# Second attention and its feed-forward: paced loads, small bias parts, first norms and scales inside the last passes

## The diff under test

- Loads of context tiles of the first pass: tile k is issued once `k - 2` first sums are done; the ternary weights' inputs come in eight parts among the loads of pass 1; sizes, rounding and signs of the weights move from passes 0 and 1 to passes 2 and 3.
- The first bias is loaded as 128 x 8 instead of being broadcast to 128 x 1024, split into a high and a low part in that shape, written to DRAM and read back as three rows. The `memset` of `ialT` goes, since the product reads three rows alone.
- The norms ahead of the feed-forward are made for four groups of 8 tiles instead of 8, 16 and 8; the first eight row maxima stand in pass 3, the first scales in `group(NR)`.
- TensorE's first up product no longer waits for the last attention tiles; the first turn of h does.
- Rounded h has four buffers instead of two; the last four roundings stand in one step.

```diff
+                sp.dma_start(b1c[:, :], b1.rearrange("(p c) -> p c", c=F // P)).then_inc(b1_moved, 16)
                 for k in range(R):
+                    after(sp, x2_half, k - 2)
                     load(0, k)
-                sp.dma_start(b1b[:, :], b1.partition_broadcast(P)).then_inc(b_in, 16)
+                sp.wait_ge(b3_made, 2)
+                sp.dma_start(b1_rows.rearrange("r (p c) -> p r c", c=F // P), bhl[:, :, :].bitcast(F32)).then_inc(b1_moved, 16)
                 sp.dma_start(b2b[:, :], b2.partition_broadcast(P)).then_inc(b_in, 16)
-                for n, w in enumerate((w1, w2)):
-                    sp.dma_start(wst[:, n, :], w.rearrange("p c w -> p (c w)")).then_inc(w_in[n], 16)
                 for i in range(1, NR):
                     for k in range(R):
                         load(i, k)
+                        if i == 1:
+                            load_w(k // 4, k % 4)
+                        if i == 2 and k == 0:
+                            sp.wait_ge(b1_moved, 32)
+                            sp.dma_start(b3[0:2, :].bitcast(F32), b1_rows[:, :]).then_inc(b1_moved, 16)
+                            sp.dma_start(b3[2:3, :].bitcast(F32), b1_rows[0:1, :]).then_inc(b1_moved, 16)
...
-        NORMED = ((0, R), (R, T - R), (T - R, T))
+        NORMED = tuple((t, t + R) for t in range(0, T, R))
...
-                                chain = early if i == NR - 1 else middle
+                                chain = normed[1] if i == NR - 1 else normed[2]
...
-                        if i == 0 and k == R - 1:
-                            b1_parts()
...
+                        if i == NR - 2:
+                            advance(normed[0], 2)
+                        if i == NR - 1:
+                            advance(normed[0], NORM_N)
+                            largest_x(k)
+                        if i == NR and k < Q:
+                            advance(first_x, 2)
...
                 def b1_parts():
-                    v.tensor_tensor(row[:, :], ident[:, 0:1], ident[:, 2:3], ALU.add).then_inc(b3_made, 1)
-                    dve.wait_ge(b_in, 32)
-                    v.tensor_copy(bh[:, :], b1b[:, :]).then_inc(b3_made, 1)
...
-                    v.tensor_tensor(bl[:, :], b1b[:, :], bh[:, :].bitcast(F32), ALU.subtract).then_inc(b3_made, 1)
...
-                    v.tensor_scalar(bl[:, :], bl[:, :], ident[:, 1:2], None, ALU.mult).then_inc(b3_made, 1)
...
-                    v.scalar_tensor_tensor(out=b3[:, :], in0=bh[:, :].bitcast(F32), scalar=row[:, 0:1], in1=bl[:, :],
-                                           op0=ALU.mult, op1=ALU.add).then_inc(b3_made, 1)
+                    dve.wait_ge(b1_moved, 16)
+                    v.tensor_copy(bhl[:, 0, :], b1c[:, :]).then_inc(b3_made, 1)
+                    dve.wait_ge(b3_made, 1)
+                    v.tensor_tensor(bhl[:, 1, :], b1c[:, :], bhl[:, 0, :].bitcast(F32), ALU.subtract).then_inc(b3_made, 1)
...
                 front(0, 0)
                 advance(norms(0, 0), LINKS)
+                b1_parts()
                 front(0, 1)
...
-                v.memset(ialT[:, :, :].bitcast(F32), 0.0).then_inc(bt_set, 1)
...
-                for t in range(R):
-                    largest_x(t)
-                advance(scale_x(0), L1)
...
-                    if 0 <= s - 5 < T:
-                        round_h(s - 5)
+                    for t in ([s - 5] if 0 <= s - 5 < T - Q else range(T - Q, T) if s == T + 1 else ()):
+                        round_h(t)
```

## What the kernel has to compute

```python
def _L1_xattn_ref(query, key, value, mask):
    e = jnp.einsum('bid,bjd->bij', query, key) * scale
    e = e - (1.0 - mask[:, :, None]) * NEG_BIG
    return jnp.einsum('bij,bjd->bid', jax.nn.softmax(e, axis=-1), value)

def bitlinear(x, w, b):            # both norms and both roundings
    xn = rmsnorm(x)                # then 127 / max|xn| per row, rounded
    xq = activation_quant(xn)
    wq = weight_quant(w)           # ternary, by the mean of |w|
    return jnp.einsum('bsi,oi->bso', xq, wq) + b

x = x + _L0_ffn_ref(_layernorm(x), w12, w3, gate_w)     # eight experts, two per row
x = x + _L1_xattn_ref(_layernorm(x), ctx, ctx, mask)
x = x + bitlinear(gelu(bitlinear(_layernorm(x), w1, b1)), w2, b2)   # 256 -> 1024 -> 256
```

## Where the time went without the edit

| | before |
|---|---|
| time, median of 3 runs | 724.7 us (722.53 to 725.42) |
| profiled execution: time / span | 727.75 us / 726.0 us |
| busy: TensorE | 567.4 us (78%) |
| busy: VectorE | 526.7 us (73%) |
| busy: ScalarE | 368.7 us (51%) |
| busy: GpSimd | 359.5 us (50%) |
| DMA | 74.80 MB, mean 103 GB/s |

### One profiled run, no edit

One profiled execution on the slowest core, in us unless ns is written; L12 is line 12 of the kernel. 1 busy time (PEld: TensorE's weight loads), 2 busy tenths in 40 slices (PEclk: granted clock), 3 DMA queues, 4 the chain that ended last, 5 costly groups with the idle time before them and its releaser, 6 DMA issues. The chain is left out here.

```text
span 726.0 us, 17427 instructions
## 1 busy us (share of the span) xinstructions
PE 567.4 (78%) x5923; PEld 492.0 (68%) x5923; DVE 526.7 (73%) x1494; ACT 368.7 (51%) x715; POOL 359.5 (50%) x387
## 2 busy tenths in 40 slices
PE   4788864009999999999999999506667747899996
PEld 4677754009999999999999999504445523565665
DVE  6987975606866666766656656239989896999997
ACT  2499752002433433443443443205676528999994
POOL 1015376749999999996000000177773225544441
PEclk9786855558999999999999999955768977999999
DMA  5997242412222222223222222294665200011112
GB/s 197 367 372 281 74 153 80 159 58 53 60 68 67 61 67 67 61 67 67 60 68 67 60 72 63 78 333 122 178 187 147 66 1 0 16 38 37 37 38 73
DMA packets 77588, 74.80 MB, mean 103 GB/s; under 512 B 44480, under 2 KB 67904, under 8 KB 76224
## 3 DMA queue, kind: packets, MB, share of 16 engines
q1 hardware_dynamic: 71360, 56.92, 25.2%
q0 software_dynamic: 6144, 16.79, 7.2%
HBM read 40.51 MB, written 23.86 MB: 89 GB/s over the span
## 5 line engine op out<-in xcount | busy, mean ns | idle before, releaser
L903 PE MATMUL banks<-z_turned,w_of_block 128*128 128x128 f16 x3408 | 205.0, 221 | 36.9 <-DMA z_turned<-z_rows 36.9
L903 PEld LDWEIGHTS banks<-z_turned,w_of_block 128*128 128x128 f16 x3408 | 193.1, 99 | 40.0 <-DVE w_of_block L976 37.0
L1150 POOL DMA_INDIRECT expert_rows_in<-expert_rows,places_of_rows x64 | 63.9, 998 | 147.5 <-POOLq L837 128.5
L984 DVE SCALAR_TENSOR_TENSOR hidden_T<-banks,blk_inv,silu_T 128x512 f32<-128x512 f32 x71 | 53.3, 751 | 102.9 <-PE banks L903 102.8
L976 DVE COPY w_of_block<-w_parts 128x4096 f16 x71 | 94.1, 1327 | 24.4 <-issue 24.4
L405 POOL DMA_INDIRECT z_rows<-z_parts,places_in_regions x64 | 62.8, 981 | 87.2 <-DVE places_in_regions L711 68.9
L949 ACT ACTIVATE hidden_T_high<-hidden_T 128x512 fp32r<-128x512 f32 x71 | 45.0, 633 | 110.2 <-DVE hidden_T L984 110.2
L916 PE MATMUL banks<-w_low,hidden_T_high 128*128 x284 | 86.0, 303 | 1.3 <-DVE hidden_T_low L990 1.3
L942 ACT ACTIVATE silu_T<-banks,blk_inv 128x512 f32<-128x512 f32 x71 | 48.8, 688 | 72.3 <-PE banks L903 72.3
L916 PE MATMUL banks<-w_high,hidden_T_low 128*128 x284 | 79.9, 281 | 0.0
L916 PE MATMUL banks<-w_high,hidden_T_high 128*128 x284 | 79.7, 281 | 0.0
(11 more groups left out here) (240 smaller groups left out, 1308.7 us busy)
## 6 DMA issues: line engine op xcount, KB each, us to landing
expert_rows<-expert_out SPq DMA_DIRECT2D x71, 128.0 KB, 1.7
w_parts<-in_w SPq DMA_DIRECT2D x7, 1024.0 KB, 7.0
x_rows<-in_x SPq DMA_DIRECT2D x8, 512.0 KB, 5.4
c_T<-in_ctx_turned SPq DMA_DIRECT2D x16, 256.0 KB, 3.7
w_low<-in_w SPq DMA_DIRECT2D x8, 512.0 KB, 8.3
c_T_in<-in_ctx_turned SPq DMA_DIRECT2D x32, 128.0 KB, 2.5
c_in<-in_ctx_rows SPq DMA_DIRECT2D x32, 128.0 KB, 2.8
out<-rows_out SPq DMA_DIRECT2D x32, 128.0 KB, 1.7
```

Of the source, the lines that this page charges most:

```text
L903: mm = pe.matmul(PS[:, 1 + half + 2 * u, hc * P:(hc + 1) * P], win[:, u, wp, c, at:at + P], zT[:, j % ZB, k, :], start=(n == 0), stop=(n = ...
L984: v.scalar_tensor_tensor(out=g[:, :], in0=PS[:, 2 + 2 * u, :], scalar=blk_inv[:, j:j + 1], in1=s[:, :], op0=ALU.mult, op1=ALU.mult).then_i ...
L1150: pool.indirect_dma_start(rows[:, k, n, :], None, y_rows[:, :], bass.IndirectOffsetOnAxis(ap=place[:, R * i + k, n:n + 1], axis=0))\
```

## Forecast, written ahead of the run

VectorE was taken as the engine to watch, starting late behind gathers. Terms -5 - 4.5 + 2 - 1.5 = -9 us, of which 8.5 was kept, gave 716.2 us, between 709 and 722.

## Measured

Slower: a run takes 1.7% more time than it did.

The kernel became slower: 736.58 us median (734.18 to 738.05, 8 runs) against 724.41 us before, ratio 1.0166 with a 95% interval of 1.0148 to 1.0184. The forecast was 716.2 us. The profiled execution took 735.85 us (span 734.0 us), 8.1 us more than the profiled one before; the medians differ by 12.2 us. The profiled execution before took 3.3 us more than its kernel's median and the one after 0.7 us less, so stages read from these two show 4 us less of the loss than the medians; which stage holds them is not known.

A forecast was written before the change was run, and what follows sets the result against it.

The forecast's parts named there:

- Front: Start of the second attention: with only three loads ahead, the fourth tile's sum begins near 480 us, 5 us won.
- Bias parts: VectorE's path: four wide operations (3.9 us) and a 0.9 us memset leave, two small ones replace them; about 4.5 us won.
- A fourth chain of norms: Norms ahead of the feed-forward: 19 small added operations, interleaved about half, cost 2 us.
- hand-over: Attention to first up product: turning and copying of the scales now overlap the last sums, about 1.5 us won.
- The end: Tail: four roundings in a row delay one sum by 2 us, later steps are shorter; within 0.5 us either way.
- The strongest way to slower: Gathers set the pace, front's gain returns as waits, added chain and maxima lengthen last passes: 728 us; chance of slower 0.06.

## Afterwards

### Why the prediction was wrong

Faster was forecast, 716.2 us; measured was slower, 736.58 us. The step that failed first is a term that the forecast booked as a small gain and whose cost it put at nothing. The bias product's operands were cut from 128 rows to the 3 that count, which dropped a memset of 0.9 us on VectorE; nothing was asked about the product itself. This is the main cause of the loss: with the product over 3 rows TensorE stayed at 1.2 GHz (granted clock 0.50) until about 623 us, over the first six tiles of the feed-forward, where before it had risen to 2.4 GHz at about 606 us, and the first eight Gelus took 32.3 us instead of 25.7. With the product alone put back to 128 rows the kernel took 728.43 us, 8.2 us less; with the three-row product alone put into the kernel before, that one took 733.33 us, 7.7 us more than the 725.68 measured beside it. Why the three-row form goes with the low clock the runs don't show.

Point by point:

- **Front, 5 us expected: right in kind, too large.** The fourth tile's sum began 5.6 us earlier (480.13 against 485.70), the first scores 3.5 us earlier. The rest went to GpSimd's gathers, which need 1.25 us each from issue to issue: VectorE's total wait for gathered rows is 20.0 us, as it was (20.3), of which about 3.5 us moved behind the first scores. The forecast named this limit and took 0.5 us off for it.
- **Bias parts, 4.5 us: right in size, though not measured alone.** Passes 0 and 1 are 4.9 us shorter; the two operations left take 0.3 us, and the memset, which the rows shown leave out, took 0.91 us in the trace before. Part of the 4.9 is the weights' work, which left these passes; but with that work back there and only paced loads and small bias parts kept, they were still 4.8 us shorter than before (45.3 against 50.1).
- **The weights' work, no term at all: the second step that failed.** About 12 us of ScalarE work moved from passes 0 and 1 to 2 and 3. On ScalarE the amount is the same; but early it partly takes the place of waits for gathers (these shrink by 2.1 us while waits for scores grow by 2.6), and late it doesn't: waits for TensorE's scores in passes 2 and 3 are 8.2 us with it and 2.0 without. Put back early, in a kernel with the other costs undone, it cut passes 2 and 3 by 7.0 us, added 1.5 to the early ones, and took the median from 724.0 to 719.82 us.
- **A fourth chain of norms, 2 us, and a hand-over shorter by 1.5 us: both mis-sized.** The hand-over shrank by 4.8 us, but the norms, maxima and scales lengthened passes 2 and 3 by 5.5 us. One VectorE operation that stood for 4.1 us beside eight GpSimd centrings, on the chain that ended last, can account for most of that; no run undid it by itself. That stand came up in all three profiled kernels with the centrings straight behind the last gather, at 4.10 to 4.12 us. Put back after the last pass, these operations gave 734.96 us: 1.6 us less, not resolved from the changed kernel.
- **The end, within 0.5 us either way: wrong.** The 2 us by which four roundings in a row delay a final sum were foreseen, and then cancelled against shorter later steps. But the later steps are paced by TensorE (1.7 us a tile before, 1.6 after), not by VectorE, so little came back, and after TensorE's 1.99 us without work its granted clock was 0.50 over one down product and one turn of h (723 to 725 us). The end grew by 3.6 us; with the roundings spread it was 15.9 us again.
- **The strongest way to slower** was seen in gathers that set the pace and in longer last passes, at 728 us. Longer last passes did come, by 12.7 us (7.2 from the weights' work, 5.5 from norms, maxima and scales); the two costs that the runs resolve on their own, the bias product and the weights' place, weren't in it.

With the bias product, the roundings and the norms put back at once the kernel took 724.0 us, the time before; with the weights early too, 719.82 us against 725.12 measured beside it. So paced loads and small bias parts are worth 5.3 us by the medians, where the forecast had 9.5 for the two; by the stages of the two profiled executions it would be 7.9, the one before having taken 2.6 us more than its median.

### What to carry to other kernels

Cutting a product's operand from 128 rows to 3 saved 0.08 us a tile at 2.4 GHz and moved the clock of all the products around it: after such an edit read the granted clock of the stretch first, and try the edit alone in the kernel before. Work moved from one pass to another isn't neutral because its engine's total is: ask which pass has a wait that hides it. And an operation that is "busy" for 4.1 us instead of 0.16 shows up in no list of waits, so compare durations of the same operation, not busy shares.

### What the runs showed of the hardware

- The time that the start of the feed-forward took went with the form of one product in all eight kernels. With 128 rows the first eight Gelus took 23.9 to 25.7 us, with 3 rows 32.2 to 35.3. From 594 to 604 us the granted clock was 0.50 both in the kernel before and in the changed one, and TensorE was busy 7.2 and 8.1 us of 10, so it was not less busy with 3 rows. From 604 to 614 us the clock was 0.88 before, 0.94 with the 128 rows put back and 1.00 in the two kernels with more put back; with 3 rows it was 0.50 in the changed kernel, in the one with the norms late and in the old one with this product alone. In the kernel with the roundings spread, also with 3 rows, it rose for a while (0.80 from 608 to 612 us) and was back at 0.50 until about 630 us.
- One idle stretch of 1.99 us at the end was followed by a down product of 1.89 us and a turn of 1.06 us at a granted clock of 0.50 (723 to 725 us), then by 1.15 and 0.61 us with the clock back at 1.00 by 726 us.
- A VectorE operation on 128x4 numbers stood for 4.1 us beside about seven GpSimd operations in a row; where the same eight ran 24 us after the last gather, before the change, VectorE's operations came in between them, none longer than 0.6 us.
